# Row coefficients of the mixture and the screen: from VectorE's bit-trick root to a power on GpSimd

**Trace summary.** How to read it: one execution, slowest core, us unless ns; L and a number is a source line. 1 busy time by engine, 2 the same in 40 slices (tenths; PEclk the granted TensorE clock), 3 DMA queues, 4 the chain that set the end, 5 groups by cost and what they waited for, 6 DMA issues and landing times. The chain is left out here.

```text
span 2797.9 us, 36809 instructions
## 1 busy us (share of the span) xinstructions
PE 2706.3 (97%) x13162; PEld 2239.4 (80%) x13162; DVE 1757.3 (63%) x2936; ACT 987.9 (35%) x2030; POOL 132.5 (5%) x141
## 2 busy tenths in 40 slices
PE   8998999999999999999999999999999987899999
PEld 5666788888788888878888888788888876688888
DVE  3777566666766666677666666776656666862221
ACT  4565333333333333342333333433333333542121
POOL 2221000000000000000000000000000000221110
PEclk9999999999999999999999999999999999999999
DMA  5321222222222222222222222222222214000000
GB/s 133 86 45 47 98 76 97 91 90 76 76 76 83 79 79 82 75 76 76 80 94 96 83 81 77 75 77 83 75 82 75 98 46 159 1 24 23 31 22 31
DMA packets 55463, 206.63 MB, mean 74 GB/s; under 512 B 6784, under 2 KB 7168, under 8 KB 53312
## 3 DMA queue, kind: packets, MB, share of 16 engines
q1 hardware_dynamic: 54976, 204.74, 22.5%
q10 hardware_dynamic: 384, 0.52, 0.1%
HBM read 196.85 MB, written 8.39 MB: 73 GB/s over the span
## 5 line engine op out<-in xcount | busy, mean ns | idle before, releaser
L853 PE MATMUL at_proj<-qr_xhi,at_whi 128*128 128x512 f32 x1536 | 616.3, 401 | 7.4 <-DVE qr_xlo L252 5.6
L855 PE MATMUL at_proj<-qr_xhi,at_wlo 128*128 128x512 f32 x1536 | 601.6, 392 | 0.0
L854 PE MATMUL at_proj<-qr_xlo,at_whi 128*128 128x512 f32 x1536 | 599.9, 391 | 0.0
L1012 ACT CAST at_ohi<-at_ov 128x512 fp32r<-128x512 f32 x128 | 75.0, 586 | 847.5 <-PE at_ov L1256 847.5
L853 PEld LDWEIGHTS at_proj<-qr_xhi,at_whi 128*128 128x128 f32 x1536 | 289.8, 189 | 64.0 <-issue 5.0
L855 PEld LDWEIGHTS at_proj<-qr_xhi,at_wlo 128*128 128x128 f32 x1536 | 289.1, 188 | 63.4
L854 PEld LDWEIGHTS at_proj<-qr_xlo,at_whi 128*128 128x128 f32 x1536 | 290.2, 189 | 56.5 <-issue 0.2
L1274 PE MATMUL at_out<-at_wohi,at_ohi 128*128 128x512 f32 x1008 | 311.5, 390 | 4.0 <-DVE at_wolo L1122 3.0
L1274 PE MATMUL at_out<-at_wohi,at_olo 128*128 128x512 f32 x1008 | 311.0, 390 | 0.0
L1274 PE MATMUL at_out<-at_wolo,at_ohi 128*128 128x512 f32 x1008 | 310.9, 390 | 0.0
L1129 DVE TENSOR_TENSOR h<-h,at_out 128x1024 f32 (+1 forms) x126 | 152.7, 1212 | 210.4 <-PE at_out L1274 210.4
(11 more groups left out here) (264 smaller groups left out, 3959.1 us busy)
## 6 DMA issues: line engine op xcount, KB each, us to landing
at_wstage<-in_w_qkv_dram SPq DMA_DIRECT2D x192, 512.0 KB, 3.6
at_ostage<-in_w_o_dram SPq DMA_DIRECT2D x128, 512.0 KB, 4.4
cv_x<-in_x_dram SPq DMA_DIRECT2D x32, 512.0 KB, 6.4
out_dram<-h SPq DMA_DIRECT2D x15, 512.0 KB, 2.6
fn_w_lo_raw<-in_w_t_dram SPq DMA_DIRECT2D x8, 512.0 KB, 10.1
fn_qka_lo_raw<-in_qka_t_dram SPq DMA_DIRECT2D x5, 512.0 KB, 11.3
fn_w_lo_raw<-in_dft_fwd_dram SPq DMA_DIRECT2D x4, 512.0 KB, 7.9
shared_raw<-in_a_route_dram SPq DMA_DIRECT2D x1, 544.0 KB, 3.5
```

The costliest lines, as they stand in the source:

```text
L853: pe.matmul(proj[:, j % 2, :], hi[:, w], x_hi[:, k, :], start=(k == 0), stop=False)
L854: pe.matmul(proj[:, j % 2, :], hi[:, w], x_lo[:, k, :], start=False, stop=False)
L855: last = pe.matmul(proj[:, j % 2, :], lo[:, w], x_hi[:, k, :], start=False, stop=(k == KT - 1))
```

**Old kernel.**

| what | value |
|---|---|
| median of 3 runs | 2802.69 us |
| the profiled execution's own time | 2799.6 us |
| its span | 2797.9 us |
| TensorE (PE) busy | 2706.3 us, 97% |
| VectorE (DVE) busy | 1757.3 us, 63% |
| ScalarE (ACT) busy | 987.9 us, 35% |
| GpSimd (POOL) busy | 132.5 us, 5% |
| mean granted TensorE clock | 0.988 |

**Reference program.**

```python
def _layernorm(x, axis=-1, eps=1e-05):
    m = jnp.mean(x, axis=axis, keepdims=True)
    v = jnp.var(x, axis=axis, keepdims=True)
    return (x - m) / jnp.sqrt(v + eps)
...
h = _L0_tok_ref(x, ...)                                # convolutions, group norms
h = h + _L0_attn_ref(_layernorm(h, axis=-1), ...)      # attention
h = h + _L0_ffn_ref(_layernorm(h, axis=-1), ...)       # "mixture": top-1 of 8 low-rank experts
h = h + _L1_attn_ref(_layernorm(h, axis=-1))           # average over the best delays (autocorrelation)
h = h + _L1_ffn_ref(_layernorm(h, axis=-1), ...)       # "final": dense product and gated low-rank terms
```

**Modification.** The chains move from VectorE to GpSimd, where the root is one power with exponent -0.5 (a table of -0.5 is set once). VectorE keeps the aggregation of the means and variances. The chains of the upper half stand behind the last two power sums in GpSimd's program.

```diff
+    POOLED = 4
+    def pool_normalizer(self, pool, link, exponent, these, variance, rstd, shift):
+        n = these.stop - these.start
+        link(pool.tensor_scalar(self.var[:, these], variance, EPS, 1.0, ALU.add, ALU.mult))
+        link(root_of(pool, rstd[:, these], self.var[:, these], exponent[:, 0:n]))
+        link(pool.tensor_tensor(self.tmp[:, these], self.mv[:, these, 0], rstd[:, these], ALU.mult))
+        link(pool.tensor_scalar(shift[:, these], self.tmp[:, these], -1.0, 0.0, ALU.mult, ALU.add))
...
     def last_stats(self, dve, i):
...
-        if i == GROUP - 1:
-            self.coefficients(dve, last)
+        last.then_inc(self.gathered, 1)
+    def gather(self, dve):
+        dve.wait_ge(self.gathered, GROUP)
+        dve.memset(self.dummy, 0.0)
+        for i in range(GROUP):
+            last = dve.bn_aggr(self.mv[:, i, :], self.st[:, i, :, :])
+        last.then_inc(self.gathered, 1)
+    def coefficients(self, pool, exponent):
+        link = Links(pool, self.norm, 1)
+        pool.wait_ge(self.gathered, GROUP + 1)
...                                   # the same four links as above
@@ sync
+                    sp.wait_ge(stats.chain, 2 * TABLED)      # only where the delay average is needed
@@ gpsimd
+                pool.memset(exponent[:, :], -0.5).then_inc(powered_by, 1)
                 tables.round(pool)
+                pool.wait_ge(powered_by, 1)
                 for t in range(NB):
                     if t in HIGH_AT:
                         which, c = HIGH_AT[t]
                         which.low(pool, (c,))
+                    if t == GROUP:
+                        rows.coefficients(pool, exponent)
                     for q, u in units_of(t):
                         powers(q, u)
+                    if t == EARLY + 3:
+                        own(first, chain)
+                    if t == EARLY + 4:
+                        next_ones(first, chain)
                 powers(QUARTERS - 1, 0)
                 powers(QUARTERS - 1, 1)
+                own(second, chain)
+                next_ones(second, chain)
                 fin.gpsimd(pool)
@@ vector
-                    if t == EARLY + 3:
-                        own(first, chain)
-                    if t == EARLY + 4:
-                        next_ones(first, chain)
+                    if t == GROUP:
+                        rows.gather(dve)
...
-                w.low(dve, (0, 1, 2, 3))
-                own(second, chain)
-                w.low(dve, (4, 5, 6, 7))
+                w.low(dve, tuple(range(w.chunks)))
...
+                dve.wait_ge(stats.chain, TABLED + OWNED)
                 link(dve.tensor_tensor(lead[:, :], lead[:, :], to.rstd[:, :], ALU.mult))
...
                 fin.weights_low(dve, s, 0)
-                next_ones(second, chain)
```

More of the change, by code:

```diff
@@ L1466 @@
 class MixtureRows:
-    LINKS = 3 + RSQRT_LINKS + 1
+    LINKS = 4
     def __init__(self, nc, ctx, h, ident, shared, tp, rstd, shift):
@@ L1481, in __init__ @@
         self.mv = small[:, 0:2 * GROUP].rearrange("p (i c) -> p i c", c=2)
-        self.var, self.tmp, self.root, self.dummy = (small[:, 8 * n:8 * n + w] for n, w in ((1, 4), (2, 4), (3, 4), (4, 1)))
+        self.var, self.tmp, self.dummy = (small[:, 8 * n:8 * n + w] for n, w in ((1, 4), (2, 4), (4, 1)))
+        self.gathered = sem("gathered")
         self.all_rstd, self.all_shift = rstd, shift
@@ L1502, in coefficients @@
             last = dve.bn_aggr(self.mv[:, i, :], self.st[:, i, :, :])
[L1503 to L1508, removed]
+        last.then_inc(self.gathered, 1)
+    def coefficients(self, pool, exponent):
+        these = slice(NB - GROUP, NB)
+        rstd, shift = self.all_rstd[:, these], self.all_shift[:, these]
+        link = Links(pool, self.norm, 1)
+        pool.wait_ge(self.gathered, GROUP + 1)
+        link(pool.tensor_scalar(self.var, self.mv[:, :, 1], EPS, 1.0, ALU.add, ALU.mult))
+        link(root_of(pool, rstd, self.var, exponent[:, 0:GROUP]))
+        link(pool.tensor_tensor(self.tmp, self.mv[:, :, 0], rstd, ALU.mult))
+        link(pool.tensor_scalar(shift, self.tmp, -1.0, 0.0, ALU.mult, ALU.add))
         assert link.n == self.LINKS
@@ L1975, in last_stages @@
         pj, wt = pjb[:, 0:ROUTED], fp[:, 0:P]
+        EARLY = 2 * QB
         to = RowTables(nc, ctx)
@@ L2005, in last_stages @@
         bound_row = sb("sc_bound_row", [1, 2])
+        exponent, powered_by = sb("sc_exponent", [P, EARLY]), sem("sc_exponent_set")
         ar_in, b_in, numbers_in = sem("mx_ar_in"), sem("mx_b_in"), sem("mx_numbers_in")
@@ L2016, in last_stages @@
         LAST = NB - 1
-        EARLY = 2 * QB
-        TABLED = 2 * stats.AFTER + 5
+        OWNED = stats.POOLED + 1
+        TABLED = 2 * stats.POOLED + 5
         LEAD_LINKS = 5
@@ L2068, in powers, with own, next_ones @@
                         .then_inc(powered, 1)
+                def own(these, link):
+                    pool.wait_ge(stats.aggregated, these.stop)
+                    stats.pool_normalizer(pool, link, exponent, these, stats.mv[:, these, 1], to.rstd, to.shift)
+                    link(pool.tensor_scalar(to.gain[:, these], to.rstd[:, these], 1.0, 1.0, ALU.add, ALU.mult))
+                def next_ones(these, link):
+                    var, gain = stats.mv[:, these, 1], to.gain[:, these]
+                    link(pool.tensor_tensor(stats.tmp[:, these], var, gain, ALU.mult))
+                    link(pool.tensor_tensor(stats.tmp[:, these], stats.tmp[:, these], gain, ALU.mult))
+                    stats.pool_normalizer(pool, link, exponent, these, stats.tmp[:, these], to.scale, to.bias)
+                    link(pool.tensor_tensor(to.scale[:, these], to.scale[:, these], gain, ALU.mult))
+                    link(pool.tensor_tensor(to.bias[:, these], to.bias[:, these], gain, ALU.mult))
+                chain = Links(pool, stats.chain, 0)
+                first, second = slice(0, EARLY), slice(EARLY, NB)
+                pool.memset(exponent[:, :], -0.5).then_inc(powered_by, 1)
                 tables.round(pool)
+                pool.wait_ge(powered_by, 1)
                 for t in range(NB):
@@ L2073, in _ @@
                         which.low(pool, (c,))
+                    if t == GROUP:
+                        rows.coefficients(pool, exponent)
                     for q, u in units_of(t):
                         powers(q, u)
+                    if t == EARLY + 3:
+                        own(first, chain)
+                    if t == EARLY + 4:
+                        next_ones(first, chain)
+                        assert chain.n == TABLED
                 powers(QUARTERS - 1, 0)
                 powers(QUARTERS - 1, 1)
+                own(second, chain)
+                assert chain.n == TABLED + OWNED
+                next_ones(second, chain)
+                assert chain.n == 2 * TABLED
                 fin.gpsimd(pool)
@@ L2202, in tops @@
                     dve.tensor_copy(zero_lag[:, these], corr[:, :, LAGS - 1]).then_inc(topped, 1)
[L2204 to L2220, removed]
                 for t in range(NB):
@@ L2232, in _ @@
                         tops(t // QB - 2)
-                    if t == EARLY + 3:
-                        own(first, chain)
-                    if t == EARLY + 4:
-                        next_ones(first, chain)
-                        assert chain.n == TABLED
+                    if t == GROUP:
+                        rows.gather(dve)
                 add(LAST)
```

**Forecast.** TensorE and VectorE alternate tile by tile, so VectorE chains open TensorE gaps. Tile 4 gives 3 + 3, the lower half 3.4 - 0.5: about 9 us off 2802.7, so 2794 us, range 2789 to 2800.

**Outcome.** About level: a run takes 0.26% less time than it did.

| | before | after |
|---|---|---|
| median, us | 2802.98 (20 runs, 2798.47 to 2805.67) | 2794.64 (20 runs, 2790.53 to 2802.25) |
| ratio | | 0.9974, 95% interval 0.9967 to 0.998 |
| the profiled execution's own time and span, us | 2799.6, 2797.9 | 2794.7, 2793.0 |
| VectorE busy, us | 1757.3 | 1743.3 |
| GpSimd busy, us | 132.5 | 149.7 |

The changed kernel is 8.3 us faster, 0.26%. The two spans differ by less, 4.9 us: in the profiled execution after, the attention, which the change does not touch, ended 3.2 us later, and what follows the start of the last add took 0.67 us longer. To take that out, the two traces are laid side by side from the start of the mixture's first normalization to the start of the last add of the kernel.

What follows compares the result with a forecast made beforehand.

Steps and rivals of the forecast that it cites:

- the sum: Over the whole kernel: 3 + 3 + 3.4 - 0.5 = about 9 us off 2802.7, so 2794 us.
- The mixture's chain (tile 4): At tile 4, with TensorE idle 5.77 us: 3 us from an earlier add, 3 us for clock and tile 5.
- The second 3 us: Behind the tile 4 gap: less slow clock, and perhaps a fold at tile 5 free of subtraction, 3 us for both.
- the fold may escape the next subtraction: At tile 5: VectorE's fold may avoid running beside GpSimd's next subtraction; counted within 3 us shared with the clock.
- the fold at tile 4 would now meet GpSimd's subtraction: At tile 4: the fold runs beside GpSimd's subtraction and loses about 2 us, leaving 3 us of about 5.
- The chains of tiles 0 to 7: Lower half: moving its two chains returns TensorE's gaps of 0.69 and 2.73 us, 3.4 us, less about 0.5 us.
- the 0.5 us for GpSimd's small operations hindering VectorE: Lower half: GpSimd's small operations slow VectorE, taking about 0.5 us off the 3.4 us returned.
- shortens nothing that ends last: Behind the loop: moving the upper half's chains frees VectorE but gains no time, since TensorE has its products.
- The slower way: Beside the last weights' low parts: GpSimd's chains block VectorE, ending at about 2806 us; slower given 0.05.
- some 13: GpSimd's chains in all: some 13 us, at 2 to 4 us each.

**Why the sum came out right, and two of its terms did not.**

The main cause: in a loop where TensorE waits for VectorE tile by tile, three chains of small dependent VectorE instructions stood ahead of what TensorE needed next: 4.7 us at tile 4 ahead of the add and the fold, 3.7 and 3.4 us at tiles 11 and 12 ahead of the next tile's expert choice, with which TensorE's gaps of 0.69 and 2.73 us ended. On GpSimd no engine was seen to wait for them, and TensorE's three gaps went from 5.77, 0.69 and 2.73 us to 2.53 us and none. With only the mixture's chain moved the kernel took 2799.9 us (3.1 us less), with only the two chains of tiles 0 to 7 moved 2797.2 us (5.4 us less), with only those of tiles 8 to 15 moved 2803.2 us (0.5 us more, none within its interval). Together that makes 8.0 us; the whole change gave 8.3 us (2802.98 to 2794.64 us). The part of tile 4 is the least certain of them: its interval is 0 to 5.6 us, and it is the traces that show where it comes from.

Point by point:

- "About 9 us less, 2794 us", in a range of 2789 to 2800: 2794.64 us. The mechanism was right; that the total came so close is luck, as two terms erred in opposite directions, by about 1.9 us too much and 1.7 us too little.
- The mixture's chain (tile 4) was put at 6 us, 3 for the gap and 3 for the clock and the next fold. The gap gave it: 5.77 us to 2.53 us, 3.2 us less. The second 3 us were too many: over three traces each, tiles 4 to 6 took 23.5, 23.5 and 21.8 us with the chain on VectorE, and 18.0, 18.2 and 20.3 us with it on GpSimd, a mean of 4.1 us and not 6; the medians say 3.1 us. The step that failed is that at tile 5 "the fold may escape the next subtraction". It did not: 2.12 us after against 2.77 us before, and 0.69 us where it runs alone. And the slow matmuls behind the gap at tile 5 come or stay away from one execution to the next, before and after.
- That the fold at tile 4 would now meet GpSimd's subtraction and lose about 2 us was right: 2.72 us instead of 0.69. With GpSimd's first two subtractions moved to tiles 8 and 9 all folds took 0.69 us and the changed kernel took 2790.4 us, 4.3 us less again.
- The chains of tiles 0 to 7 (made at tiles 11 and 12) were put at 2.9 us: their gaps, 3.4 us, less 0.5. That is mis-sized: tiles 11 to 15 took 29.3 us in three of four traces with these chains on VectorE and 28.2 us in the fourth, the one that the forecast was read from, and 24.7 us in all four traces with them on GpSimd. So the chains usually cost 4.6 us, because slow matmuls (16 products in 2.82 us instead of 2.02) follow the gap of 2.7 us. And the 0.5 us for GpSimd's small operations hindering VectorE were not seen: TensorE had no gap left at tiles 11 and 12. A part of the 3.7 us at tile 11 was hindrance itself: the chain's first operation took 1.06 us instead of 0.17 beside GpSimd's power sum of 1.27 us. What that part is worth was not tested (timelines of the kernel before):

```profile
2429.36 1.06 DVE L1460 TENSOR_SCALAR ts_var<-ts_mv 128x8 f32<-128x8 f32 x1
...
2429.13 1.27 POOL L2067 TENSOR_TENSOR shared<-shared_raw 128x512 fp32r<-128x512 f32 x1 [5.58 <-ACT shared_raw L2098]
```

- That moving the chains of tiles 8 to 15, behind the loop, "shortens nothing that ends last" was right. From tile 15 to the last add all eight traces have 337.8 us.
- The slower way, GpSimd's chains blocking the low parts of the last weights on VectorE, did not come. VectorE made the eight parts in 10.78 us without a break; before, two batches of four took 6.22 and 4.63 us. It was GpSimd that waited: its chains took 18.65 us in all, not the forecast "some 13", and the one beside the low parts 6.7 us instead of the 2.8 us that the same chain took at tile 11. (The power itself took 1.65 us on eight columns, forecast 1.6.) Its chains after, the same forms beside those subtractions and then without them (GpSimd's timeline):

```profile
2466.47 2.50 POOL L62 TENSOR_TENSOR rt_rstd<-ts_var,sc_exponent 128x8 f32<-128x8 f32 x1
...
2469.90 1.05 POOL L1466 TENSOR_SCALAR rt_shift<-ts_tmp 128x8 f32<-128x8 f32 x1
...
2473.02 1.64 POOL L62 TENSOR_TENSOR rt_scale<-ts_var,sc_exponent 128x8 f32<-128x8 f32 x1
...
2475.03 0.20 POOL L1466 TENSOR_SCALAR rt_bias<-ts_tmp 128x8 f32<-128x8 f32 x1
```

Still open: how much of the 8.3 us is clock. The three gaps alone account for 3.2 + 3.4 = 6.7 us, and the gap at tile 5, 2.16 us before and 1.50 us after, for 0.7 more; slow matmuls are the likely rest, but no run held the clock and varied the gaps. No run kept the chains on VectorE and only put them behind the instruction that TensorE waits for, either, so whether that would give as much is not shown.

**What to carry to other kernels.**

A chain of tiny dependent instructions costs by its place and not by its busy time: ask which instruction of the same engine stands behind it, and who waits for that. Moving it pays where it opens a gap on the engine that bounds (5.4 us for the 7.1 us of chain at tiles 11 and 12) and gives nothing where that engine has work queued (none for about 6 us behind the loop). Before moving work to GpSimd, look at what GpSimd already does beside VectorE's two-input operations: shifting two subtractions by a few tiles took the changed kernel from 2794.6 to 2790.4 us, by the medians half as much again as the whole change (six runs, and the intervals still overlap).

**What the runs showed of the hardware that was not expected.**

- A gap of TensorE of 2.73 or 2.74 us was followed by slow matmuls in three traces and by full clock in a fourth, with the same instructions; a gap of 2.53 us was followed by a lower granted clock in all three traces that had it (0.78 and 0.65 in two windows of 3 us in the changed kernel's). One trace is thus a poor guide to what a gap of this length costs.
- Contention between the two engines goes both ways and by whole instructions: a VectorE fold of 0.69 us that started 0.17 us after a GpSimd subtraction of 2.34 us took 2.72 us, ending 0.55 us behind it, and a GpSimd operation on 8 columns took 1.05 us instead of 0.20 beside VectorE's subtractions, in which VectorE lost nothing that could be seen.
